# Residual gates moved to the front of GpSimd's queue, two layer norms given to ScalarE, expert weights reordered, the last store halved

## The chip, the cores and the metric

The kernel runs on one core of a Trainium2 chip. The metric is the device time of one execution in microseconds (us), and the time of a kernel is the median of its runs. The engines are PE (TensorE matmul; PEld is its weight load), DVE (VectorE), ACT (ScalarE), POOL (GpSimd) and SP (SyncE, which here only issues DMAs). Each engine works its own instruction list strictly in order, and semaphores join the lists.

## The reference

One transformer block with adaptive layer norm: 2 batch entries of 1024 tokens, 128 features. Six vectors (shift, scale and gate for each half) come from `silu(c) @ wmod`. The two gates `ga` and `gb` keep their sign, and their size is at least 0.25.

```python
h = _layernorm(x) * (1 + ca) + sa
x = x + ga * attention(h)          # 16 heads of 8, softmax over 1024 keys, w_in, w_out with biases
h = _layernorm(x) * (1 + cb) + sb
x = x + gb * experts(h)            # 8 experts of 3 layers, the best 2 per token weighted by the softmax of gate_w
```

## The kernel before

**Tiling.** The 2048 tokens are 16 tiles of 128 (`NT`), in 4 groups of 4 tiles (`GT`, `G`); groups 0 and 1 belong to batch entry 0, groups 2 and 3 (`GB` and `GB + 1`) to entry 1. Attention works on 32 head pairings of 16 pairs, in `ROUNDS` = 32 rounds: a round is one pair of heads and one half of the queries, and has 8 tiles of scores, so there are `STEPS` = 256 of them.

**The score stage.** Each of the 256 steps is one `row_scores` (two matmuls of 48x512, L1050) on PE and one `max_tile` on DVE (a maximum over 128x1024 in PSUM, L755). PE has two pairs of banks for them, so `row_scores(i)` waits until `max_tile(i - 2)` is done (L1046). After every 8 tiles `max_join` (L762) forms the negative row maximum of the round. GpSimd's `split_max` (L421 to L424) parts it into three bf16 numbers, PE's `max_transpose` (L1056) turns them into rows, ACT's `rows_of_max` (L616) copies them, and GpSimd's `shift_rows` (L431) stores them by DMA beside the queries. Only then can `key_scores` of that round (L1068) run, which subtract the maximum within the matmul; ACT takes the exponential (L639), and `attend` (L1082) multiplies with the values. PE runs 18 rows ahead (`AHEAD`): a first loop `for i in range(AHEAD)` holds 18 row scores with the late projections (`project_v` L1004, `project_qk` L995), the transposes of groups 2 and 3 and `gate_rows` (the matmuls of the two gates, L1015). Then 87 turns `j` follow, each with three row scores, six key scores and three attends. The first attend of a round waits on the row maxima of the next round (L1079). From turn `TAIL` = 80 on there are no row scores left, and the turns carry the first steps of the second half: `spread_sums` (L1127), `project_out` (L1135), `xn_transposes` (L984), `gate` (L1148).

**The start.** DVE takes the statistics of the layer norm (`ln_stats`, L733 and L738), GpSimd the reciprocal deviation (`rstd_of`, L405), and DVE normalises (`ln_norm`, L748), for groups 0 and 1 at once, for group 2 ahead of `rest_of(0, 0)` and for group 3 at the end, right in front of `max_tile(0)`. SP and GpSimd each issue 12 small DMAs that stack queries and keys for the first pair of heads (`first_pair`, L255 and L258); the first six of each must land before `row_scores(0)`. GpSimd issues them behind its `rstd_of` work. `residual_gates` (five GpSimd operations over 128x512, L447 to L451) stands behind `shift_rows(0)`, and `residual_input` (L458 to L465) behind `shift_rows(1)`.

**The experts.** 16 visits (8 experts for each batch entry), three layers; PE runs `first_layer` one visit ahead and `last_layer` two behind (`BEHIND`), for two groups `j` each. GpSimd prepares the weights: `split_weights(v)` (L476, L478: two parts in a reduced type) has three buffers and waits on the second layer of visit `v - 3`; `scale_last(v)` (L485: third-layer weights times `gb`) has four and waits on the last layer of visit `v - 4`. Before, `weights(v)` does both for one visit. `split_rows(2)` and `split_rows(3)` (L495, L497) split the inputs of batch entry 1 between visits 5 and 7. SP loads raw weights as soon as the parts before are done (`next_weights`). DVE forms the second part of the first layer (`split_h1`, L818), weighs the second (`weigh`, L826) and does the routing of entry 1 between visits 4 and 6 (`route_logits`, `route_first`, `route_second`, L884 to L911); PE's `gate_transposes(1)` (L1191) waits for it at turn 7. At the end ACT copies a group's sums (`sums_out`, L693), PE turns them back (`turn_back`, L1199), DVE adds the residual (`add_back`, L915) and SP stores (L377).

Of the kernel before, what the change touches and what calls it, by code (L numbers as in the profile page):

```python
# [6 lines left out]
def adaln_block(nc, x, w_in, b_in, w_out, b_out, gate_w, gate_b, w1, b1, w2, b2, w3, b3, c, wmod, b_in_cols, out):  # L7
# [37 lines left out]
    with ctx:  # L45
# [3 lines left out]
        def sem(name):  # L49
# [33 lines left out]
        minus_half = sb("minus_half", [P, NT])  # L83
        xn = sb("xn", [P, 2, GT, E])
# [53 lines left out]
        consts, stacks_set, gates_raw = (  # L138
            sem(s) for s in ("consts", "stacks_set", "gates_raw"))
# [66 lines left out]
        def cwT_bank(g):  # L206

            return (4, 5, 7, 6)[g]

# [75 lines left out]
        def _(sp):  # L285
# [89 lines left out]
            for g in range(G):  # L375
                sp.wait_ge(out_rdy, g + 1)
                sp.dma_start(out_t[:, tiles(g), :], y_out[:, tiles(g), :]).then_inc(out_done, 16)  # L377
            sp.wait_ge(out_done, 16 * G)
# [3 lines left out]
        def _(pool):  # L382
# [169 lines left out]
        def _(act):  # L552
# [51 lines left out]
            for j in range(2):  # L604
                upper_part(GB, j)
            v_by_heads(1)
            act.wait_ge(mod_mm, 3)
            nc.scalar.copy(g_raw[:, :, :, :], ps[:, AV, :].rearrange("p (m b e) -> p m b e", m=2, b=B)).then_inc(gates_raw, 1)
            for j in range(2):
                upper_part(GB + 1, j)  # L610
# [8 lines left out]
            v_by_heads(G - 2)  # L619
            v_by_heads(G - 1)  # L620
# [31 lines left out]
            for j in range(TURNS):  # L652
                if 2 * j < CLUSTERS:
                    exponentials(6 * j, 2)
                if j == 1:
                    rows_of_max(1)
# [3 lines left out]
                if 2 * j < CLUSTERS - 1:  # L660
                    exponentials(6 * j + 2, 1)
                ended(j, (1, 2))
# [55 lines left out]
            sums_out(3)  # L718
# [3 lines left out]
        def _(dve):  # L722
# [594 lines left out]
```

## Time and profile before

| what | value |
|---|---|
| time, median of 3 runs (lowest, highest) | 458.92 us (455.59, 461.57) |
| the profiled execution, its span | 458.01 us, 456.2 us |
| PE busy, DVE busy, ACT busy, POOL busy (share of the span) | 94%, 86%, 79%, 34% |
| mean granted TensorE clock | 0.981 of full speed |
| score stage (first to last `max_tile`) | 21.4 to 331.3 us |
| last store issued | 453.4 us |

The profile is one execution, taken by the hardware profiler. A row of a timeline gives the start in us, the length in us, the engine (with q: its queue, a DMA issue), the source line, the operation, output<-input with shapes, how often, and in square brackets how long the engine sat idle before it and what ended that. A row of windows gives for one stretch the busy time of each engine with the number of instructions, the granted TensorE clock as a share of full speed (1.00 is 2.4 GHz, 0.50 is 1.2 GHz), and the DMA share and GB/s. The chain is the work followed back from the last instruction to what released each step.

### The profile page before, as it was taken

The numbers are of one execution on the slowest core, as the hardware profiler recorded it, in microseconds if no ns is written. First come the engines' busy times: TensorE is split into PE (matmuls) and PEld (weight loads), VectorE is DVE, ScalarE is ACT, GpSimd is POOL, SyncE is SP. The second block draws the span as 40 slices with busy tenths as digits, with TensorE's granted clock in tenths as the row PEclk, the third lists the DMA queues.
The fourth block names the chain that finished last, engine by engine and source line by source line (L and its number), as shares of the span: only waits on it lengthen the run. The fifth ranks groups of instructions, "written<-read, shape, count | busy, mean of one in ns | idle before, by whom it ended". The sixth has DMA issues, their size and how long they took to land.

```text
span 456.2 us, 9992 instructions
## 1 busy us (share of the span) xinstructions
PE 429.8 (94%) x3668; PEld 173.2 (38%) x3668; DVE 394.1 (86%) x523; ACT 358.5 (79%) x552; POOL 157.1 (34%) x318
## 2 busy tenths in 40 slices
PE   8896899999999999989999999999999999899996
PEld 7542222222222222222222222222245466566663
DVE  4999699999999999989999999999945487787474
ACT  1564698989989899878999989999847686678682
POOL 5808877122331212321212112121115143935330
PEclk9999799999999999999999999999979899999999
DMA  6134011203112032130312213120000053326343
GB/s 157 30 45 67 4 23 25 34 13 39 23 26 36 11 38 41 25 54 11 37 36 30 30 19 38 19 30 8 6 4 5 5 161 121 115 85 203 114 142 90
DMA packets 26299, 22.78 MB, mean 50 GB/s; under 512 B 8788, under 2 KB 21114, under 8 KB 26250
## 3 DMA queue, kind: packets, MB, share of 16 engines
q1 hardware_dynamic: 23434, 21.12, 22.9%
q0 software_dynamic: 2528, 0.43, 0.7%
q10 hardware_dynamic: 288, 0.59, 0.5%
q8 instruction: 29, 0.48, 0.4%
q14 instruction: 20, 0.16, 0.1%
HBM read 13.33 MB, written 1.11 MB: 32 GB/s over the span
## 4 chain that ended last, share of the span: by engine, by line
DVE 54%; PE 33%; POOL 5%; issue 4%; ACT 2%; DMA 1%; ACTq 0%; DVEq 0%; POOLq 0%
DVE tile_max L755 47%; PE ps L1082 7%; PE ps L1184 5%; PE ps L1160 4%; PE ps L1170 4%; PE ps L1068 4%; PE ps L1050 3%; PE ps L1127 1%; DVE neg_max L762 1%; POOL xg L465 1%; PE ps L1135 1%; ACT probs L639 1%; DMA x_sb<-in_L_attn_qkv_dram 1%; PE ps L995 1%; PE ps L1181 1%
## 5 line engine op out<-in xcount | busy, mean ns | idle before, releaser
L755 DVE TENSOR_REDUCE tile_max<-ps 128x2 f32<-128x1024 f32 x256 | 295.7, 1214 | 10.2 <-PE ps L1050 10.0
L639 ACT ACTIVATE probs<-ps 128x1024 f32<-128x1024 f32 x341 | 264.7, 808 | 44.2 <-PE ps L1068 39.6
L1082 PE MATMUL ps<-probs,VS 128*9 128x256 f32 x2048 | 145.4, 387 | 0.8 <-ACT max_rows L616 0.8
L1068 PE MATMUL ps<-QS,KS 51*128 51x512 bf16 x512 | 135.8, 386 | 3.6 <-ACT probs L639 1.5
L1050 PE MATMUL ps<-KS,QS 48*128 48x512 bf16 x512 | 119.7, 387 | 9.4 <-DVE tile_max L755 3.8
L1082 PEld LDWEIGHTS ps<-probs,VS 128*9 128x9 f32 x2048 | 39.7, 90 | 81.1 <-issue 52.3
L431 POOL DMA_DIRECT2D QS<-max_rows x64 | 35.6, 558 | 86.8 <-ACT max_rows L616 86.8
L1068 PEld LDWEIGHTS ps<-QS,KS 51*128 51x128 bf16 x512 | 33.7, 94 | 69.5 <-issue 35.7
L1050 PEld LDWEIGHTS ps<-KS,QS 48*128 48x128 bf16 x512 | 25.9, 93 | 74.8 <-DVE tile_max L755 47.5
L421 POOL TENSOR_TENSOR max_parts<-neg_max,zeros 128x8 bf16<-128x8 f32 x32 | 6.3, 197 | 120.7 <-DVE neg_max L762 120.7
L818 DVE TENSOR_TENSOR h_parts<-h1T,h_parts 128x512 fp32r<-128x512 f32 x32 | 24.2, 760 | 19.4 <-ACT h_parts L677 19.4
L1160 PE MATMUL ps<-x_parts,w_parts 128*128 128x512 f32 x96 | 36.4, 488 | 1.8 <-POOL w_parts L478 1.8
L676 ACT ACTIVATE h1T<-ps,b1T 128x512 f32<-128x512 f32 x32 | 22.1, 690 | 19.8 <-PE ps L1160 19.7
L1170 PE MATMUL ps<-h_parts,w_parts 128*128 128x512 f32 x96 | 28.1, 401 | 0.5 <-DVE h_parts L818 0.5
L1160 PEld LDWEIGHTS ps<-x_parts,w_parts 128*128 128x128 f32 x96 | 17.6, 193 | 14.6 <-issue 9.3
L677 ACT ACTIVATE h_parts<-ps,b1T 128x512 fp32r<-128x512 f32 x32 | 21.9, 683 | 0.0
L485 POOL TENSOR_TENSOR w3g<-w3s,gates 128x128 f32<-128x128 f32 x16 | 9.4, 590 | 34.6 <-PE ps L1184 27.1
L1170 PEld LDWEIGHTS ps<-h_parts,w_parts 128*128 128x128 f32 x96 | 17.9, 188 | 5.8 <-issue 1.0
L1184 PE MATMUL ps<-h2T,w3g 128*128 128x512 f32 x32 | 16.8, 605 | 0.0
L1184 PE MATMUL ps<-k_parts,w3g 128*128 128x512 f32 x32 | 15.9, 592 | 0.0
L476 POOL TENSOR_TENSOR w_parts<-w,zeros 128x256 fp32r<-128x256 f32 x16 | 13.0, 810 | 5.8 <-PE ps L1170 5.7
L826 DVE TENSOR_TENSOR k_parts<-k_parts,q_parts 128x512 f32<-128x512 f32 x16 | 13.5, 851 | 0.1
(127 smaller groups left out, 349.4 us busy)
## 6 DMA issues: line engine op xcount, KB each, us to landing
q_parts<-cw_rows_dram SPq DMA_DIRECT2D x16, 512.0 KB, 3.9
w<-in_L_ffn_w_dram SPq DMA_DIRECT2D x32, 64.0 KB, 2.3
attnT<-o_sb SPq DMA_DIRECT2D x126, 8.0 KB
KS<-k_parts SPq DMA_DIRECT2D x30, 48.0 KB
QS<-q_parts SPq DMA_DIRECT2D x30, 48.0 KB
x_sb<-in_L_attn_qkv_dram SPq DMA_DIRECT2D x4, 256.0 KB, 5.3
QS<-max_rows POOLq DMA_DIRECT2D x64, 3.0 KB, 1.9
w3s<-in_L_ffn_w_dram SPq DMA_DIRECT2D x16, 64.0 KB, 1.9
```

Source lines behind the costliest of these rows:

```text
L431: nc.gpsimd.dma_start(QS[row:row + PARTS, slot, half * HALF:(half + 1) * HALF], max_rows[a * PARTS * CH:(a + 1) * PARTS * CH, u % 4, :]).t ...
L639: nc.scalar.activation(probs[:, first % NH:first % NH + wide, :], ps[:, bank:bank + wide, :], ACT.Exp, scale=SCALE).then_inc(probs_rdy, wide)
L676: nc.scalar.activation(h1T[:, at], ps[:, j, :], ACT.Relu, bias=b1T[:, e:e + 1])
L677: nc.scalar.activation(h1_parts[:, 0, at], ps[:, j, :], ACT.Relu, bias=b1T[:, e:e + 1]).then_inc(h1_rdy, 1)
L755: nc.vector.tensor_reduce(tile_max[:, (i // KT) % 4, i % KT, :], ps[:, bank:bank + 2, :], AX.X, ALU.max).then_inc(tile_done, 1)
L818: nc.vector.tensor_tensor(h1_parts[:, 1, at], h1T[:, at], h1_parts[:, 0, at].bitcast(f32), ALU.subtract).then_inc(h1_split, 1)
L1050: ins = mm(ps[:, SMAX0 + 2 * (i % 2) + a, :], QS[r:r + R0, slot, at:at + P], KS[r:r + R0, slot, keys * HALF:(keys + 1) * HALF], start=True ...
L1068: mm(ps[:, ST0 + h % 3, :], KS[r:r + ROWS, slot, kt * P:(kt + 1) * P], QS[r:r + ROWS, slot, half * HALF:(half + 1) * HALF], start=True, st ...
L1082: ins = mm(ps[c * 32:c * 32 + D + 1, AV, 0:QW], VS[:, 2 * n + a, kt, 0:D + 1], probs[:, (2 * i + a) % NH, q * QW:(q + 1) * QW], start=(kt ...
L1160: ins = mm(ps[:, j, :], w12_parts[:, v % 3, wp, 0, :], x_parts[:, sp, cols(g)], start=(n == 0), stop=(n == 2))
L1170: ins = mm(ps[:, 2 + j, :], w12_parts[:, v % 3, wp, 1, :], h1_parts[:, sp, tokens(v, j)], start=(n == 0), stop=(n == 2))
L1184: mm(ps[:, 4 + g, :], w3g[:, v % 4, :], h2(v, j), start=False, stop=(e == NX - 1)).then_inc(h3_mm, 1)
```

## The change

1. **Gates first.** `gate_rows` moves on PE from step 7 of the first loop to right after `modulation`, and loses its wait on all four groups; ACT copies the raw gates after it has normalised group 2; `residual_gates` moves on GpSimd from behind `shift_rows(0)` to in front of `split_max(0)`. `keep_busy` writes bank 0 and falls from 10 to 7 here.
2. **Normalising on ScalarE.** Groups 2 and 3 are normalised by ACT (`normal_rows`: Identity with a scale and a bias per row). GpSimd computes the bias, minus mean times reciprocal deviation, in two small operations behind the last `rstd_of`. On DVE the two `ln_norm` go, and `rest_of` and `lower_part` change order.
3. **The first loop of PE.** The transposes of groups 2 and 3 stand at steps 1 and 4, `project_v` at 2, 3 and 9 to 14, `project_qk` at 5 to 8, `max_transpose(0)` at 10 instead of 12. The bias term of the values is added by DVE at step 14 instead of 16. `max_transpose(1)` and `rows_of_max(1)` move from turn 1 to turn 0.
4. **The seam at turn 80.** `spread_sums(0)` and `(1)` no longer stand together in front of the attends; each stands behind some. `project_out(0)` goes to the end of the turn. Behind the last turn `spread_sums(2)` stands in front of the gate transposes.
5. **Expert weights.** From visit 5 on GpSimd does `split_weights(v)`, then `scale_last(v - 1)`, and `split_rows` behind the pairs of visits 5 and 6.
6. **The last group in halves.** Copy, turn back, addition and store of group 3 in two halves of 256 columns; the second half is stored from ACT's queue.

```diff
             for g in range(G):
                 rstd_of(g, 0)
+            link(nc.gpsimd.tensor_scalar(mean_rstd[:, :], mv[:, GB * GT:, 0], -1.0, None, ALU.mult))
+            pool.wait_ge(ln_rstd, G)
+            nc.gpsimd.tensor_tensor(mean_rstd[:, :], mean_rstd[:, :], rstd[:, GB * GT:], ALU.mult).then_inc(shift_rdy, 1)
             nc.gpsimd.memset(VS[:, :, :, D:D + 1], 1.0).then_inc(stacks_set, 1)
             first_pair(pool, 1)
...
+            residual_gates()
             for u in range(ROUNDS):
                 split_max(u)
                 shift_rows(u)
-                if u == 0:
-                    residual_gates()
...
-            scale_last(4)
-            weights(5)
-            split_rows(GB)
-            weights(6)
-            split_rows(GB + 1)
-            for v in range(7, VISITS):
-                weights(v)
+            for v in range(5, VISITS):
+                split_weights(v)
+                scale_last(v - 1)
+                if v in (5, 6):
+                    split_rows(GB + v - 5)
+            scale_last(VISITS - 1)
...
+            def normal_rows(g):
+
+                act.wait_ge(shift_rdy, 1)
+                act.wait_ge(xnT_mm, g - 1)
+                for t in range(GT):
+                    at = g * GT + t
+                    ins = nc.scalar.activation(xn[:, g % 2, t, :], x_sb[:, at, :], ACT.Identity,
+                                               bias=mean_rstd[:, at - GB * GT:at - GB * GT + 1], scale=rstd[:, at:at + 1])
+                ins.then_inc(xn_rdy, 1)
+
+            normal_rows(GB)
+            act.wait_ge(mod_mm, 3)
+            nc.scalar.copy(g_raw[:, :, :, :], ps[:, AV, :].rearrange("p (m b e) -> p m b e", m=2, b=B)).then_inc(gates_raw, 1)
             modulate(GB, 0, GATE, 0, 1)
+            normal_rows(GB + 1)
             v_by_heads(0)
             modulate(GB + 1, 0, AV, 0, 1)
...
-            sums_out(3)
+            act.wait_ge(h3_mm, 2 * VISITS)
+            for n in range(2):
+                nc.scalar.copy(hT[:, last_cols(n)], ps[:, 3 + G, n * W // 2:(n + 1) * W // 2]).then_inc(accT_rdy, 1)
+            act.wait_ge(out_rdy, G + 1)
+            act.dma_start(out_t[:, half_tiles(1), :], y_out[:, half_tiles(1), :]).then_inc(out_done, 16)
...
-            ln_norm(x_sb, 2, 0)
             rest_of(0, 0)
             rest_of(0, 1)
-            for n in range(2 * GB):
-                lower_part(n // 2, n % 2)
-                if n + 2 < 2 * GB:
-                    rest_of((n + 2) // 2, n % 2)
+            lower_part(0, 0)
+            lower_part(0, 1)
+            rest_of(1, 0)
             modulation(slice(2, 6), 2, 1)
-            ln_norm(x_sb, 3, 0)
+            rest_of(1, 1)
+            lower_part(1, 0)
+            lower_part(1, 1)
...
             modulation(range(2, 6), 1)
-            xn_transposes(GB, 0, GATE)
-            keep_busy(10)
+            gate_rows()
+            keep_busy(7)
...
                 row_scores(i, 0)
...
+                if i == 1:
+                    xn_transposes(GB, 0, GATE)
+                if i in (2, 3):
+                    project_v(2 * i - 4)
+                    project_v(2 * i - 3)
+                if i == 4:
+                    pe.wait_ge(gates_raw, 1)
                     xn_transposes(GB + 1, 0, AV)
+                if 5 <= i < 9:
+                    project_qk(GB + (i - 5) // 2, (i - 5) % 2)
+                if i == 10:
                     max_transpose(0)
+                if 9 <= i < 15:
+                    project_v(2 * i - 14)
+                    project_v(2 * i - 13)
...
-                if j == 1:
-                    max_transpose(1)
-                if j == TAIL:
-                    pe.wait_ge(tile_done, STEPS)
-                    spread_sums(0)
-                    spread_sums(1)
                 attends(j, 0)
                 if 2 * j < CLUSTERS - 1:
                     key_scores(6 * j + 2)
                 attends(j, 1)
+                if j == TAIL:
+                    pe.wait_ge(tile_done, STEPS)
+                    spread_sums(0)
                 if j < TAIL:
                     row_scores(AHEAD + 3 * j, 0)
+                if j == 0:
+                    max_transpose(1)
...
             pe.wait_ge(probs_rdy, 2 * STEPS)
+            spread_sums(GB)
             pe.wait_ge(o_rdy, ROUNDS)
             gate_transposes(0)
-            spread_sums(GB)
```

## Rows read from the trace of the kernel before

**Rows 1.** The page's part 5, the costliest group: count, busy, mean ns, idle before.
```profile
L755 DVE TENSOR_REDUCE tile_max<-ps 128x2 f32<-128x1024 f32 x256 | 295.7, 1214 | 10.2 <-PE ps L1050 10.0
```

**Rows 2.** Timeline of DVE from 21 to 54 us.
```profile
21.41 3.48 DVE L755 TENSOR_REDUCE tile_max<-ps 128x2 f32<-128x1024 f32 x3
...
30.58 0.17 DVE L762 TENSOR_REDUCE neg_max<-tile_max 128x8 f32<-128x16 f32 x1
...
44.33 2.35 DVE L755 TENSOR_REDUCE tile_max<-ps 128x2 f32<-128x1024 f32 x2 [0.49 <-PE ps L1050]
50.01 3.65 DVE L755 TENSOR_REDUCE tile_max<-ps 128x2 f32<-128x1024 f32 x3 [3.33 <-PE ps L1050]
```

**Rows 3.** Timeline of POOL from 14 to 60 us.
```profile
18.61 1.67 POOL L258 DMA_DIRECT2D KS<-k_parts  x3
...
21.07 1.73 POOL L255 DMA_DIRECT2D QS<-q_parts  x3
...
30.84 0.20 POOL L421 TENSOR_TENSOR max_parts<-neg_max,zeros 128x8 bf16<-128x8 f32 x1 [8.05 <-DVE neg_max L762]
...
37.12 2.00 POOL L447 TENSOR_SCALAR g_sgn<-g_raw 128x512 f32<-128x512 f32 x1
...
43.72 1.26 POOL L451 TENSOR_TENSOR gates<-g_abs,g_sgn 128x512 f32<-128x512 f32 x1
```

**Rows 4.** Timeline of PE from 20 to 50 us.
```profile
20.74 0.39 PE L1050 MATMUL ps<-KS,QS 48*128 48x512 bf16 x2 [2.09 <-DMA KS<-k_parts]
...
41.77 0.59 PE L1068 MATMUL ps<-QS,KS 51*128 51x512 bf16 x3 [1.34 <-DVE bout_bc L855]
...
46.03 0.28 PE L1056 MATMUL ps<-ident_bf,max_parts 128*24 128x128 bf16 x1 [0.35 <-POOL max_parts L424]
```

**Rows 5.** Windows: PE, PEld, DVE, ACT, POOL busy, granted clock, DMA share, GB/s.
```profile
18.60:20.80 2.20, 0.11 (x3) 0.09 (x2) 2.08 (x7) 1.30 (x2) 2.02 (x5) 1.00 0.37 58
...
40.30:43.70 3.40, 1.28 (x11) 0.35 (x9) 3.40 (x4) 1.43 (x2) 3.16 (x3) 0.97 0.43 89
43.70:50.20 6.50, 5.36 (x31) 1.29 (x27) 2.68 (x4) 3.35 (x6) 4.80 (x10) 0.50 0.29 32
...
333.80:340.60 6.80, 6.80 (x43) 3.56 (x42) 1.21 (x2) 2.00 (x4) 0.99 (x2) 0.51 0.01 2
```

**Rows 6.** Timeline of PE at the seam, at 332 us.
```profile
332.47 2.71 PE L1127 MATMUL ps<-rsum,head_cols 64*128 64x128 f32 x16 [0.61 <-DVE rsum L835]
```

**Rows 7.** The chain that ended last, from 335 to 365 us (start, length).
```profile
335.18 1.82 PE ps L1082 x16
...
339.02 1.78 PE ps L1135 x8
...
341.34 0.98 PE ps L1082 x16
...
342.64 1.09 PE ps L1135 x8
...
363.80 1.10 PE ps L1127 x8
```

**Rows 8.** Timeline of PE in the expert visits.
```profile
366.27 0.96 PE L1170 MATMUL ps<-h_parts,w_parts 128*128 128x512 f32 x3 [0.49 <-DVE h_parts L818]
...
399.31 0.99 PE L1160 MATMUL ps<-x_parts,w_parts 128*128 128x512 f32 x3 [1.79 <-POOL w_parts L478]
...
406.73 1.04 PE L1191 MATMUL ps<-ident,cw 128*8 128x128 f32 x8 [0.38 <-DVE cw L911]
```

**Rows 9.** Timeline of DVE in the expert visits: one `weigh` beside `split_rows`, one without.
```profile
395.87 1.78 DVE L826 TENSOR_TENSOR h2T<-h2T,q_parts 128x512 f32<-128x512 f32 x1
...
403.00 0.68 DVE L826 TENSOR_TENSOR h2T<-h2T,q_parts 128x512 f32<-128x512 f32 x1
```

**Rows 10.** The four stores of L377, 256 KB each, from issue to landing.
```profile
L377 SPq DMA_DIRECT2D out_dram<-xg x4: 372/403/505, 442.1 to 453.4; - x4
...
DMA to landing us min/median/max: 2.4/3.3/4.7
```

More of the change, by code:

```diff
@@ L137, in adaln_block @@
         win_in, wmod_in, c_in, bias_in, late_in = (sem(s) for s in ("win_in", "wmod_in", "c_in", "bias_in", "late_in"))
[L138 to L139 removed]
+        consts, stacks_set, gates_raw, shift_rdy = (
+            sem(s) for s in ("consts", "stacks_set", "gates_raw", "shift_rdy"))
         exp_c, silu_rdy, mod_mm, mod_rdy, gates_rdy, wout_rdy, xg_rdy = (
@@ L208, in cwT_bank, with half_tiles, last_cols @@
             return (4, 5, 7, 6)[g]
+        def half_tiles(n):
+            at = (G - 1) * GT + n * GT // 2
+            return slice(at, at + GT // 2)
+        def last_cols(n):
+            at = (G - 1) * W + n * W // 2
+            return slice(at, at + W // 2)
         def tiles_of(b):
@@ L374, in _ @@
                     next_weights(v + 3)
-            for g in range(G):
+            for g in range(G - 1):
                 sp.wait_ge(out_rdy, g + 1)
                 sp.dma_start(out_t[:, tiles(g), :], y_out[:, tiles(g), :]).then_inc(out_done, 16)
-            sp.wait_ge(out_done, 16 * G)
+            sp.wait_ge(out_rdy, G)
+            sp.dma_start(out_t[:, half_tiles(0), :], y_out[:, half_tiles(0), :]).then_inc(out_done, 16)
+            sp.wait_ge(out_done, 16 * (G + 1))
         @block.gpsimd
@@ L600, in _ @@
                     upper_part((n + 2) // 2, n % 2)
+            def normal_rows(g):
[9 more added lines that the diff above has]
+            nc.scalar.copy(g_raw[:, :, :, :], ps[:, AV, :].rearrange("p (m b e) -> p m b e", m=2, b=B)).then_inc(gates_raw, 1)
             modulate(GB, 0, GATE, 0, 1)
+            normal_rows(GB + 1)
             v_by_heads(0)
             modulate(GB + 1, 0, AV, 0, 1)
[L604 to L610, printed above, removed]
+            for n in range(2 * GB):
+                upper_part(GB + n // 2, n % 2)
             def rows_of_max(u):
@@ L618, in _ @@
             rows_of_max(0)
-            v_by_heads(G - 2)
-            v_by_heads(G - 1)
+            for g in range(1, G):
+                v_by_heads(g)
             def output(u):
@@ L954, in _ @@
             add_back(2)
-            add_back(3)
+            for n in range(2):
+                dve.wait_ge(back_mm, G + n)
+                nc.vector.tensor_tensor(y_out[:, half_tiles(n), :],
+                                        ps[:, n, 0:W // 2].rearrange("p (t e) -> p t e", t=GT // 2),
+                                        x2[:, half_tiles(n), :], ALU.add).then_inc(out_rdy, 1)
         @block.tensor
@@ L964, in keep_busy @@
                 for _ in range(times):
-                    mm(ps[:, AV, 0:P], ident[:, :], ident[:, :], start=True, stop=True)
+                    mm(ps[:, 0, 0:P], ident[:, :], ident[:, :], start=True, stop=True)
             def modulation(parts, bank):
@@ L1137, in project_out @@
                 ins.then_inc(y_mm, 1)
-            def attends(j, slot):
-                for i in ATTENDS.get(7 * j + slot, []):
-                    attend(i)
             def gate(g):
@@ L1238, in _ @@
                 if j == TAIL:
-                    project_out(0)
+                    spread_sums(1)
                 if j == TAIL + 2:
@@ L1249, in _ @@
                 attends(j, 5)
+                if j == TAIL:
+                    project_out(0)
                 if AHEAD + 3 * j + 2 < STEPS:
@@ L1283, in _ @@
             turn_back(2)
-            turn_back(3)
+            for n in range(2):
+                pe.wait_ge(accT_rdy, G + n)
+                for t in range(GT // 2):
+                    at = ((G - 1) * GT + n * GT // 2 + t) * P
+                    ins = tr(ps[:, n, t * P:(t + 1) * P], hT[:, at:at + P], ident[:, :])
+                ins.then_inc(back_mm, 1)
 _INS = ["L0_attn_qkv", "L0_attn_w_in", "L0_attn_b_in", "L0_attn_w_out", "L0_attn_b_out", "L0_ffn_gate_w",
```

28 lines of the change are left out of this document (4 added, 24 removed).

## The prediction, made before the change was run

> **What bounds the kernel now.** I read the costliest groups first: DVE's 256 maxima take 1.214 us each, 295.7 us in all, and DVE stood idle 10 us in front of them, nearly all of it waiting for PE's row scores [rows 1]. So two thirds of the span is DVE's, and in its steady part no edit here touches the rate. What can be won is DVE's idle time, the start, and what follows the last maximum, where PE leads.
>
> The timeline of DVE puts the idle time in one place: 0.49 us at 43.8 and 3.33 us before 50.01 [rows 2], of the 10 us. To see whose fault it is I went from there to POOL and PE. GpSimd works on the residual gates from 37.12 to 44.98 us [rows 3], so the split of round 1's maximum, which comes about a round after 30.58 [rows 2], near 40, begins only when they end; PE's transpose for it waits on GpSimd and starts at 46.03 [rows 4], ACT copies, the first attend waits for that copy, and the row scores queue behind the attend. PE also waited 1.34 us at 41.77 for DVE's bias addition [rows 4]. The windows show what follows: PE had been busy 1.28 of 3.40 us, and then the granted clock is 0.50 (1.2 GHz) for 6.5 us, in which DVE is busy only 2.68 us [rows 5].
>
> The same picture stands at the seam. PE waits 0.61 us for DVE's reciprocals, the two spreads take 2.71 us [rows 6], and then the clock is 0.51 for 6.8 us [rows 5], with attends that take 1.82 us where the same number takes 0.98 later [rows 7].
>
> **The parts.** All sums are against the profiled execution, 458.01 us (span 456.2), which lies 0.9 below the median of 458.92 and inside the runs' spread.
>
> *Start.* DVE had normalised group 3 right up to 21.41, while the first row scores were done at 20.74 + 0.39 = 21.13 [rows 2, 4]. Without the two `ln_norm` DVE is free about 1.3 us earlier. But row scores 0 wait for a DMA [rows 4], and GpSimd's sixth DMA, issued from 18.61 [rows 3], cannot come earlier: in its queue, in front of the DMAs, stand two new operations on 128x8, near 0.20 us each [rows 3] with a gap, some 0.5 us. So what is late next is GpSimd's queue, not DVE. ACT's eight normalising activations lie behind its parts of q and k and in front of the first transpose at step 1; they cost the path nothing as long as that transpose is fed. Gain 0.1 us; bounds: 1.3 gained if the DMA lands with SP's, 0.5 lost.
>
> *Gates first.* GpSimd has issued its last starting DMA at 21.07 + 1.73 = 22.8; the gates take 44.98 - 37.12 = 7.86 us, so they end near 30.7, when the maximum of round 0 comes at 30.58 [rows 2, 3]. Round 0's split is not held up, and round 1's begins at once. `max_transpose(0)` at step 10 comes about when PE would issue row scores 10; it and the later `project_v`, which each wait on ACT's copy of the group before, cost DVE up to half a us near step 14. Moving the bias addition takes PE's 1.34 us, which DVE did not feel. Gone are 0.49 + 3.33 us [rows 2], if the clock no longer falls there; I expect that, since PE's 3.4 us of near idleness go too. Gain 3.8; bounds: 0.5, if the clock falls all the same, since in the low stretch DVE lost 6.50 - 2.68 = 3.8 us [rows 5], and 4.3.
>
> *Seam.* In front of the spreads now stand attends that PE can do at once, so the 0.61 us [rows 6] go. Two spreads cost 2 x 1.10 = 2.20 us at full clock, so 0.51 of 2.71 goes [rows 6, 7]. If the clock holds, three attends save (1.82 - 0.98) / 2 = 0.42 each, 1.26, and a `project_out` 1.78 - 1.09 = 0.69 [rows 7]. Sum 3.07, and everything behind is shifted as a whole, because DVE's residual, norm and routing hang on `project_out`, which moves with PE. Gain 3.1; bounds 0.6 (the wait alone) and 4.0 (0.6 and half of the 6.8 us at the low clock [rows 5]). Behind the last turn the spread of group 2 goes ahead of the gate transposes, so DVE has `normalise(2)` behind it when the second layer's input comes; the wait of 0.49 us [rows 8] goes. Gain 0.5; bounds 0 and 1.0, since ACT's gate columns come later by the length of a spread.
>
> *Expert weights.* PE waits 1.79 us for the weights of visit 7 [rows 8], because GpSimd splits group 3's rows in front of them. In the new order `split_weights(7)` no longer waits behind `scale_last(5)` and `scale_last(6)`, which wait on last layers; GpSimd runs ahead by about a turn and that wait goes. But DVE is next: PE waits on its routing at 406.73 already [rows 8]. DVE gets faster only as far as GpSimd's row splits stop running beside it: one `weigh` takes 1.78 us beside them and 0.68 without [rows 9]. With the split of group 3's rows done some 4.7 us earlier, in front of a stretch where DVE waits for ACT, I take 1.7; bounds 0 (DVE as long as before) and 2.9 (1.79 + 1.10). The steady visits 8 to 15 are PE's and keep their length.
>
> *End.* The chain of copy, transposes and addition is two instructions deeper but half as long each; DVE still has to add group 2 first, so it ends about when it did. The stores of 256 KB land 2.4 us after issue at best [rows 10]. Half of one lands no later: gain 0.3; bounds 0 and 0.8. The Trainium skill (DMA: Bandwidth & Descriptors, Issuing engines are not separate DMA queues) says that starting DMAs on several engines saves only the time to issue them; by it the gain would be one issue, 0.40 us [rows 10], and the time 0.1 us lower.
>
> Sum: 0.1 + 3.8 + 3.1 + 0.5 + 1.7 + 0.3 = 9.5, so 458.0 - 9.5 = 448.5 us. Two per cent of 458.92, about what a measurement of this kernel can tell from no change, is 9.2: the line is at 449.7, and the forecast lies just beyond it.
>
> **Rivals.**
>
> *The clock falls all the same at one of the two places.* For it: the attends and the spreads have few columns or few rows, and the clock also fell at places where PE had not been wholly idle [rows 5]. Against: in 18.60 to 20.80 PE was busy 0.11 of 2.20 us and the clock stayed at 1.00 [rows 5], so not every gap costs it. At the seam it takes back 3.1 - 0.6 = 2.5, at the start 3.8 - 0.5 = 3.3: 451 to 452 us; at both, 454.3. The Trainium skill (TensorE: Matmul & The Clock Gate, What's actually happening) has the low clock as the default, which only activity lifts; by it the gap at 18.60 speaks for this rival in a run where it falls less luckily. Chance 0.20.
>
> *The expert visits give nothing, DVE being the bound there.* GpSimd does the same splits, and they stretch whatever DVE does beside them [rows 9]. Then 1.7 is missing: 450.2. The Trainium skill (GPSIMD Engine Reference, Specifications) states that GpSimd and VectorE share their SBUF interfaces and contend where VectorE has two SBUF inputs; by it the moved work only stretches another `weigh`. The trace agrees with it: 1.78 against 0.68 us [rows 9]. Chance 0.10.
>
> *The gates are not first after all.* If ACT's copy or GpSimd's operations run late, the split of round 0, its transpose at step 10 and with it every row score wait; each us beyond about 31.7 us is a us of DVE. Stretched like the `weigh` by half, 3.9 us more: some 3 us lost, 451.5. Chance 0.05.
>
> *Slower: the clock is low through the first 18 steps.* PE's gap in front of step 0 stays (2.1 us), the stage now holds `gate_rows` and all of `project_v` in a new order, and at 1.2 GHz PE can't feed DVE: in the low stretch DVE lost 3.82 of 6.50 us, 0.59 of the time [rows 5]. Over the 20 us of these steps that is 11.8 us, 448.5 + 11.8 = 460.3. It decides from some 17 us of low clock on, where the loss reaches the whole gain. Against it is that the same gap cost nothing before [rows 5]. Chance 0.04.
>
> *Better:* the bounds add where they are independent, and the clock holds in the tail too: 445 to 446. Chance 0.06.
>
> **How the numbers follow.** The forecast has 0.55, with its own range 446 to 451. Of it some seven in ten lie below 449.7; with the better case that gives 0.47 for faster by over 2%. The rest of it, the clock, the visits and the gates make 0.49 for within 2%; slower is 0.04. The range of 445.5 to 453.5 takes in the forecast, the single clock fall, the idle visits and the late gates, and leaves out both falls together, the slow stage and the far end of the better case.
>
> **What would show it.** The changed kernel's trace should have no DVE wait over 1 us between 22 and 60 us; the gates on GpSimd from about 23 to 31; a granted clock of 1.00 from 40 to 50 and after the last maximum; attends at the seam of 0.98 for 16 matmuls; no wait of L1160 on GpSimd's weights, and the gate transposes of entry 1 about 2 us nearer to the end of the score stage than the 75.5 us of before (331.3 to 406.7, beyond the seam's own 3.6). First row scores still near 20.8, set by GpSimd's DMAs. Wrong would be: a clock of 0.50 at either place, a new wait of row scores on `v_rdy` or the transposed maximum, or DVE as long as before in the visits.

## The result, and the profile after

The changed kernel takes 452.4 us (median of 18 runs, 448.19 to 457.37), the kernel before 457.79 us beside it: a ratio of 0.990 (0.987 to 0.993). That is inside the range of 445.5 to 453.5 and within 2%, but 3.9 us above the forecast of 448.5. The profiled execution took 452.0 us (span 450.1). Ratios here leave out the slow runs, those over 1.5% above the fastest of the same kernel; medians are over all runs.

The stages of the two profiled executions, each read from the starts of the rows that end it (us):

| stage | before | after | gain | forecast |
|---|---|---|---|---|
| start to the maximum of round 0 | 30.58 | 30.40 | 0.18 | 0.1 |
| round 0 to round 3 | 32.83 | 31.01 | 1.82 | 3.8 |
| round 3 to round 31 | 267.89 | 266.34 | 1.55 | 0 |
| last maximum to the gate transposes of entry 0 | 31.47 | 30.80 | 0.67 | 3.1 |
| from there to the first second layer | 3.50 | 1.57 | 1.93 | 0.5 |
| from there to the gate transposes of entry 1 | 40.46 | 40.48 | -0.02 | 1.7 |
| from there to the end of the last addition | 46.68 | 46.51 | 0.17 | 0.3 |
| sum | 453.41 | 447.11 | 6.30 | 9.5 |

DVE's idle time in front of the maxima fell from the 10.2 us of [rows 1] to 7.8 (part 5 of the page):

```profile
L782 DVE TENSOR_REDUCE tile_max<-ps 128x2 f32<-128x1024 f32 x256 | 295.7, 1216 | 7.8 <-PE ps L1079 7.7
```

The timeline of DVE shows where the rest stands:

```profile
21.23 9.14 DVE L782 TENSOR_REDUCE tile_max<-ps 128x2 f32<-128x1024 f32 x8 [1.04 <-PE ps L1079]
30.40 0.17 DVE L789 TENSOR_REDUCE neg_max<-tile_max 128x8 f32<-128x16 f32 x1
...
38.40 1.22 DVE L782 TENSOR_REDUCE tile_max<-ps 128x2 f32<-128x1024 f32 x1 [0.47 <-PE ps L1079]
40.98 0.17 DVE L789 TENSOR_REDUCE neg_max<-tile_max 128x8 f32<-128x16 f32 x1
...
48.48 3.49 DVE L782 TENSOR_REDUCE tile_max<-ps 128x2 f32<-128x1024 f32 x3 [1.67 <-PE ps L1079]
```

The 3.33 us of [rows 2] have become 1.67, and a new wait of 0.47 (with 0.24 at 35.57) makes round 1 end 0.97 us later than before. GpSimd did what was forecast (its timeline, against [rows 3]): the gates run from 22.80 to 30.70 and the split of round 0 follows at once.

```profile
22.80 2.03 POOL L463 TENSOR_SCALAR g_sgn<-g_raw 128x512 f32<-128x512 f32 x1
...
29.43 1.27 POOL L467 TENSOR_TENSOR gates<-g_abs,g_sgn 128x512 f32<-128x512 f32 x1
30.66 0.20 POOL L437 TENSOR_TENSOR max_parts<-neg_max,zeros 128x8 bf16<-128x8 f32 x1
```

PE's timeline has the reason for the new wait: PE stands idle twice until ScalarE has copied the values, in front of projections of v behind which the next row scores queue.

```profile
20.80 0.61 PE L1079 MATMUL ps<-KS,QS 48*128 48x512 bf16 x4 [1.78 <-DMA KS<-k_parts]
...
34.52 0.68 PE L1034 MATMUL ps<-w_in_sb,hT 128*128 128x128 f32 x4 [0.63 <-ACT VS L583]
...
37.13 0.68 PE L1034 MATMUL ps<-w_in_sb,hT 128*128 128x128 f32 x4 [0.63 <-ACT VS L583]
...
41.01 0.39 PE L1079 MATMUL ps<-KS,QS 48*128 48x512 bf16 x2 [0.85 <-DVE tile_max L782]
```

And the windows (columns as in [rows 5]) show that the clock fell all the same: in the first rounds where it fell before, and behind the last maximum later than at the seam of [rows 5]:

```profile
36.00:41.00 5.00, 3.08 (x20) 1.68 (x18) 4.50 (x6) 1.55 (x8) 0.00 (x0) 1.00 0.36 46
42.00:48.00 6.00, 5.60 (x32) 1.41 (x33) 4.81 (x5) 3.99 (x6) 4.28 (x6) 0.50 0.41 63
346.00:354.00 8.00, 8.00 (x43) 2.56 (x36) 4.92 (x21) 3.27 (x5) 0.29 (x1) 0.50 0.02 3
```

At the seam itself, up to 336 us, the wait for DVE's reciprocals is gone and the clock is not low; sixteen matmuls of an attend take 1.05 us there. Behind the gate matmuls, at about 345 us, they take 1.89 (timeline of PE):

```profile
328.25 1.05 PE L1111 MATMUL ps<-probs,VS 128*9 128x256 f32 x16
...
343.24 1.06 PE L1165 MATMUL ps<-gate_wT,hT 128*128 128x8 f32 x8
344.23 0.39 PE L1097 MATMUL ps<-QS,KS 51*128 51x512 bf16 x2
344.55 1.21 PE L1165 MATMUL ps<-gate_wT,hT 128*128 128x8 f32 x8
...
347.62 1.89 PE L1111 MATMUL ps<-probs,VS 128*9 128x256 f32 x16
```

The low stretches of the two profiled executions add up to the same, about 17 us, and the mean granted clock is 0.981 in both. The same holds over the runs: the median of the mean clock is 0.981 for the 18 runs of the changed kernel, and 0.981 for the 59 runs of the kernel before that were taken beside the experiments. At 0.981 the changed kernel takes 451.4 to 452.7 us (6 runs) and the kernel before 456.3 to 458.3 (18 runs). So at the same clock the change is worth some 4 us; the higher clock that was forecast on top of that did not come.

### The profile page after: what moved, and what is told of

The parts are those of the page before. It is cut to its first block, busy times and chain, and to the rows that moved or that the text cites. A ratio compares the mean times of both kernels' runs of the same rounds, so it can differ in the third digit from the quotient of the medians.

```text
span 450.1 us, 9986 instructions
## 1 busy us (share of the span) xinstructions
PE 428.8 (95%) x3662; PEld 172.0 (38%) x3662; DVE 393.8 (88%) x516; ACT 361.5 (80%) x561; POOL 159.3 (35%) x320
## 4 chain that ended last, share of the span: by engine, by line
DVE 56%; PE 31%; POOL 4%; issue 4%; ACT 2%; DMA 1%; DVEq 0%; ACTq 0%; POOLq 0%
DVE tile_max L782 49%; PE ps L1111 7%; PE ps L1201 5%; PE ps L1097 4%; PE ps L1177 4%; PE ps L1187 3%; PE ps L1079 3%; DVE xn L775 1%; DVE neg_max L789 1%; DMA x_sb<-in_L_attn_qkv_dram 1%; POOL rstd L418 1%; PE ps L1025 1%; DVE stats L760 1%; DVE h2T L852 1%; ACT probs L662 1%
## 5 line engine op out<-in xcount | busy, mean ns | idle before, releaser
L1097 PE MATMUL ps<-QS,KS 51*128 51x512 bf16 x512 | 137.3, 389 | 1.5 <-ACT probs L662 0.7
L844 DVE TENSOR_TENSOR h_parts<-h1T,h_parts 128x512 fp32r<-128x512 f32 x32 | 23.0, 723 | 17.7 <-ACT h_parts L700 17.7
L1177 PE MATMUL ps<-x_parts,w_parts 128*128 128x512 f32 x96 | 37.8, 504 | 0.0
L492 POOL TENSOR_TENSOR w_parts<-w,zeros 128x256 fp32r<-128x256 f32 x16 | 10.8, 672 | 25.4 <-PE ps L1187 22.3
L852 DVE TENSOR_TENSOR k_parts<-k_parts,q_parts 128x512 f32<-128x512 f32 x16 | 15.7, 990 | 0.1
L494 POOL TENSOR_TENSOR w_parts<-w,w_parts 128x256 fp32r<-128x256 f32 x16 | 15.3, 955 | 1.3
```

The source lines that it names most:

```text
L844: nc.vector.tensor_tensor(h1_parts[:, 1, at], h1T[:, at], h1_parts[:, 0, at].bitcast(f32), ALU.subtract).then_inc(h1_split, 1)
L1097: mm(ps[:, ST0 + h % 3, :], KS[r:r + ROWS, slot, kt * P:(kt + 1) * P], QS[r:r + ROWS, slot, half * HALF:(half + 1) * HALF], start=True, st ...
L1177: ins = mm(ps[:, j, :], w12_parts[:, v % 3, wp, 0, :], x_parts[:, sp, cols(g)], start=(n == 0), stop=(n == 2))
```

## The experiments

The theory after the result: the change moves work as foreseen, but the clock still falls, at places that differ from one execution to the next, and that is where the missing part of the forecast went. Rivals: the new waits on ScalarE's copies, contention in the visits, and parts that are worth nothing at any clock. No kernel here leaves out any computation; "idle work" is matmuls whose output nobody reads.

**1. Idle work at steps 15 to 18 (changed kernel).**

```diff
+                if i in (15, 16):
+                    keep_early(i - 13)
...
+                if j == 0:
+                    keep_early(1)
```

> The changed kernel with six idle matmuls of 128 columns (0.34 us each) on PE, whose output nobody reads: two behind row scores 15, three behind row scores 16, one ahead of row scores 18. Theory (the clock that falls at 41.7 us takes back the gain of the early gates): the granted clock is 1.00 from 41 to 49, DVE's wait of 1.67 us at 48.48 goes, the maximum of round 2 comes about 1.7 us earlier than 52.00, time 450.3. Rival (DVE waits there because round 1 itself is late, whatever the clock): the clock is 1.00 but round 2 still comes within 0.3 us of 52.0 and the time stays at 452. Third case: the idle matmuls do not hold the clock, it is 0.50 for some 6 us as before, and the time is 452 to 452.5.

451.84 us (5 runs, 449.13 to 453.64), ratio 0.990 (0.986 to 0.994): no faster than the change, where 450.3 was expected. The windows and DVE's timeline say why:

```profile
24.00:32.00 8.00, 8.00 (x20) 2.96 (x18) 5.61 (x5) 3.25 (x9) 6.51 (x5) 0.50 0.36 48
41.00:49.00 8.00, 6.99 (x45) 3.93 (x45) 7.50 (x9) 3.95 (x10) 1.90 (x7) 1.00 0.32 50
```

```profile
30.23 1.23 DVE L782 TENSOR_REDUCE tile_max<-ps 128x2 f32<-128x1024 f32 x1 [1.32 <-PE ps L1084]
32.78 1.23 DVE L782 TENSOR_REDUCE tile_max<-ps 128x2 f32<-128x1024 f32 x1 [1.32 <-PE ps L1084]
```

From 41 to 49 the clock held, and from the maximum of round 1 to that of round 2 it took 9.32 us in place of 11.02: the 1.7 us of the theory. But this execution had a fall that the profile of the change did not show, from 23 to 34 us, and round 0 ended at 34.03. The tail (what follows the last maximum), untouched, stayed at 1.00.

**2. The gate matmuls spread, and 3. wide idle matmuls beside them (changed kernel).**

```diff
+                if j == TAIL + 3:
+                    gate_half(0, 0)
                 attends(j, 0)
...
-                    gate(0)
+                    gate_half(0, 1)
...
-                    gate(1)
+                    gate_half(1, 0)
...
                 attends(j, 4)
+                if j == TAIL + 3:
+                    gate_half(1, 1)
```

```diff
                 for half in range(2):
                     gate_half(g, half)
+                    if g < GB:
+                        mm(ps[:, 3, :], ident_bf[:, :], KS[:, 0, 0:HALF], start=True, stop=True)
```

> The changed kernel with the sixteen gate matmuls of 8 columns behind the score stage in four parts, put between key scores and attends, in place of two stretches of 1.1 us that follow each other closely. Theory (the clock falls at 345.4 us because these two stretches leave TensorE nearly without work though it is shown as busy): the clock stays at 1.00 from 345 to 356, sixteen matmuls of an attend take 1.05 us and not 1.89, the last attend ends 2 to 4 us sooner after the last maximum (29.8 us in the changed kernel), time 449. Rival (the fall belongs to the whole stretch, not to the gates): the clock is 0.50 for some 10 us again and the time stays at 452.

> The changed kernel with one idle bf16 matmul of 512 columns (0.21 us) behind each half of the two gate stretches, four in all, whose output nobody reads; the gates stay where they are. Theory (the narrow gate matmuls let the clock fall): clock 1.00 from 345 to 356, 0.85 us paid for the idle work, some 3 us won, time 450. Rival (the fall belongs to the whole stretch): 0.50 again, time 452.9.

Spread: 452.84 us (4 runs, 448.32 to 456.96), 0.988 (0.982 to 0.994), where 449 was expected. Wide: 449.39 us (6 runs, 448.46 to 455.16), 0.982 (0.979 to 0.986), where 450 was expected. In both profiles the tail is at 1.00, and from the last maximum to the gate transposes of entry 0 it took 27.02 and 27.57 us instead of 30.80. Yet the first experiment had the same tail at 1.00 and 26.83 us with the gates untouched, so this does not show that the gates are the cause. Both had the early fall too, as the wide one's window shows, and round 0 ended at 34.68 and 35.38:

```profile
23.00:35.00 12.00, 11.67 (x30) 4.71 (x30) 7.91 (x7) 6.40 (x14) 7.72 (x6) 0.50 0.37 50
```

In front of the first row scores PE had stood idle for 2.39, 2.83 and 2.85 us in experiments 1, 2 and 3, and 1.78 in the profile of the change. The row of experiment 3 (timeline of PE):

```profile
21.22 0.81 PE L1079 MATMUL ps<-KS,QS 48*128 48x512 bf16 x4 [2.85 <-DMA KS<-k_parts]
```

**4. The kernel before, with the weights of visit 3 scaled later.**

```diff
-                if u == 16:
+                if u == 18:
                     scale_last(3)
```

> The kernel BEFORE with one edit: GpSimd scales the last-layer weights of visit 3 in round 18 and not in round 16, so that it no longer waits for their transfer between two rounds of maxima. Theory (1.6 us of the 6.1 us between the two profiled executions is this transfer's landing, 3.8 us after issue before and 2.2 after, and not the change's doing): the wait of DVE of 2.04 us at 202.05 goes, later rounds come 1.6 to 2.0 us earlier, time 456.0 against 457.8. Rival (the long landing was a chance of that execution and the wait is mostly 0.4 us in the kernel before too): time 457.4, within 0.5 us of before.

456.23 us (10 runs), ratio 0.998 (0.995 to 1.002): no difference that can be measured, as the rival has it. The wait is gone where it was (9.41 us from round 17 to 18; before 11.45, after 9.82). What GpSimd had waited for there is the landing of one DMA, in the kernel before 3.8 us after its issue at 195.92, in the changed one 2.2 us after its issue at 193.96 (timelines of GpSimd):

```profile
199.75 0.45 POOL L485 TENSOR_TENSOR w3g<-w3s,gates 128x128 f32<-128x128 f32 x1 [7.59 <-DMA w3s<-in_L_ffn_w_dram]
```

```profile
196.16 0.45 POOL L501 TENSOR_TENSOR w3g<-w3s,gates 128x128 f32<-128x128 f32 x1 [5.96 <-DMA w3s<-in_L_ffn_w_dram]
```

In the four kernels of experiments 1, 2, 3 and 5, which kept the place, the same distance is 10.94, 10.02, 9.96 and 11.29 us. So the 1.55 us between rounds 3 and 31 lie within what one unchanged place gives from execution to execution. The interval leaves room for 2 us; how often the kernel before has the long wait stays open.

**5. More idle work ahead of the first row scores (changed kernel), and 6. all of it together, the scaling in round 18 included.**

```diff
             gate_rows()
-            keep_busy(7)
+            keep_busy(14)
```

> The changed kernel with fourteen and not seven idle matmuls (0.25 us each) on PE behind the residual gates' matmuls, in front of the first row scores. Theory (PE stood idle there for 2.39, 2.83 and 2.85 us in the three profiled executions in which the clock then fell to 0.50 from 22 to 33 us and the first round ended at 34.0 to 35.4, and for 1.78 us in the one where it stayed at 1.00 and the round ended at 30.40): the gap is under 1.2 us, the clock is 1.00 from 20 to 36, the first round ends by 31, and the time is 450.5, with a narrower spread than 448 to 457. Rival (the fall comes from what steps 1 to 6 hold, not from the gap): 0.50 again somewhere from 22 to 33, the first round at 34 or later, time 452.

> The changed kernel with all of it together: fourteen idle matmuls ahead of the first row scores, the six of 128 columns at steps 15 to 18, the four of 512 columns beside the gates, and the scaling of visit 3's last-layer weights in round 18 in place of 16. Theory (three falls of the clock, each of which comes in some executions and not in others, stand between the forecast and the median): mean granted clock 0.995 or more in nearly every run, time 446.5 to 448 with a spread of about 2 us. Rival (the idle work costs what it saves, or the clock falls at other places): time 449.5 to 452, clock near 0.985.

Experiment 5: 451.37 us (4 runs, 449.06 to 457.02), 0.985 (0.980 to 0.991); the narrower spread that was expected did not come. PE's timeline has the gap at 1.25 us, and the windows the clock at 1.00 from 22 to 33 and, with the gates as the change has them, in the tail; it fell from 42 to 49, where this kernel has no idle work.

```profile
21.18 0.61 PE L1079 MATMUL ps<-KS,QS 48*128 48x512 bf16 x4 [1.25 <-DMA KS<-k_parts]
```

```profile
22.00:33.00 11.00, 10.16 (x46) 4.19 (x44) 10.83 (x11) 8.77 (x18) 9.53 (x12) 1.00 0.34 48
42.00:48.00 6.00, 5.48 (x31) 1.26 (x32) 5.18 (x5) 4.25 (x6) 4.21 (x8) 0.50 0.35 42
345.00:356.00 11.00, 10.67 (x103) 5.29 (x103) 5.30 (x21) 7.54 (x14) 3.29 (x4) 1.00 0.02 5
```

Experiment 6: 448.44 us (6 runs, 447.10 to 451.82), 0.981 (0.977 to 0.985). A mean clock of 0.995 was expected in nearly every run; two of the six have it, two more 0.994. The profiled run was the slowest, and its clock fell at a third place, right behind the two waits for ScalarE's copies (PE, then DVE):

```profile
34.80 0.68 PE L1034 MATMUL ps<-w_in_sb,hT 128*128 128x128 f32 x4 [0.64 <-ACT VS L583]
...
37.40 1.20 PE L1034 MATMUL ps<-w_in_sb,hT 128*128 128x128 f32 x4 [0.63 <-ACT VS L583]
```

```profile
39.60 1.23 DVE L782 TENSOR_REDUCE tile_max<-ps 128x2 f32<-128x1024 f32 x1 [1.40 <-PE ps L1084]
```

**7. Idle work in those two waits as well, and from there 8. gates and seam undone, 9. visits and end undone.**

```diff
+                if t == 0 and g >= GB:
+                    pe.wait_ge(q_hi, G)
+                    keep_early(2, ST0)
                 if t == 0 and g >= 1:
                     pe.wait_ge(v_rdy, g)
```

Experiment 8 puts `residual_gates` behind `shift_rows(0)` again, both `spread_sums` ahead of `attends(j, 0)`, `project_out(0)` and `spread_sums(GB)` at their old places. Experiment 9 has GpSimd's old list from visit 4 on and `sums_out(3)`, `turn_back(3)`, `add_back(3)` and one store.

> The kernel with all idle work together, and two more idle matmuls of 128 columns (0.68 us) in each of the two places where PE waits 0.63 us for ScalarE's copies of v, at steps 11 and 13. Theory (the fall at 37 us in the profiled execution of the kernel before this one began in these two waits): no stretch at 0.50 between 20 and 56 us, mean clock 0.994 or more in nearly all runs, time 447 to 448. Rival (the fall comes from the small matmuls of that stretch whatever stands in the gaps): falls there as often as before, time 448.4 with runs up to 452.

> The same, with two parts of the change undone: the residual gates are computed behind the first round's shift, as in the kernel before, and the seam has its old order (both spreads in front of the attends, the spread of group 2 behind the gate transposes). Forecast: 3.8 us of the gates and 3.6 of the seam are lost again, 455. Theory A (both gains are the clock's, and the idle work holds it): from the maximum of round 1 to that of round 2 9.3 to 10 us, from the last maximum to the gate transposes of entry 0 28.2 us against 27.56 (only the wait of 0.61 us returns), time 449. Theory B (the chain behind the late gates costs time of itself): from round 1 to round 2 12 us or more with the clock at 1.00 in front of it; at the seam a stretch at 0.50 of 3 to 7 us and 30 us or more, time 453 to 455.

> The same, with two other parts undone: GpSimd's old order among the expert visits, and the last group copied, turned, added and stored whole. Forecast: 1.7 us of the visits and 0.3 of the end are lost again. From the gate transposes of entry 0 to those of entry 1 the changed kernel takes 42.05 us, from those to the end of the last addition 46.5. Theory (the visits gain nothing, since DVE's normalisation of group 3 beside GpSimd's row splits takes back 1.14 us of it, and the halves give 0.1 to 0.2): 42.0 to 42.4 and 46.6 to 46.7, time within 0.5 us of the kernel with the idle work. Forecast's case: 43.7 and 46.8, time 2 us more.

Experiment 7: 447.91 us (6 runs, 447.07 to 451.11), 0.985 (0.980 to 0.990). Experiment 8: 452.84 us (10 runs, 449.2 to 456.02), 0.993 (0.989 to 0.998). Experiment 9: 447.39 us (4 runs, 446.84 to 451.34), 0.985 (0.978 to 0.993). All three profiles have the clock at 1.00 from 20 to 440 us, so their stages compare without it. In what follows seven, eight and nine are these three. Here is what seven has (windows):

```profile
20.00:56.00 36.00, 32.95 (x232) 14.65 (x231) 33.34 (x33) 25.05 (x53) 24.25 (x38) 1.00 0.28 41
326.00:358.00 32.00, 31.06 (x287) 17.21 (x288) 18.22 (x59) 23.25 (x37) 10.73 (x17) 1.00 0.03 7
```

- *Gates.* From round 1 to round 3: 18.85 us with them first, 19.69 with them late. At full clock the move is worth 0.84 us in the new first loop, which no experiment undoes.
- *Seam.* From the last maximum to the gate transposes: 27.56 and 27.57. At full clock the new order is worth nothing.
- *Spread of group 2.* From the gate transposes to the first second layer: 1.58 and 3.50, that is 1.92, of which 1.43 is left at the gate transposes of entry 1 (42.04 and 43.47). In the old order PE waits again (timeline of eight, as in [rows 8]):

```profile
357.80 0.96 PE L1205 MATMUL ps<-h_parts,w_parts 128*128 128x512 f32 x3 [0.48 <-DVE h_parts L845]
```

- *Visits.* Between the two gate transposes 42.04 and 42.48: 0.44. Nine has the wait of PE for weights back, 1.78 us, but waits less for DVE. The waits of nine, then those of seven (timelines of PE):

```profile
373.18 0.66 PE L1005 MATMUL ps<-ident,xn 128*128 128x128 f32 x4 [0.17 <-DVE xn L770]
...
388.63 0.95 PE L1185 MATMUL ps<-x_parts,w_parts 128*128 128x512 f32 x3 [1.78 <-POOL w_parts L492]
...
396.02 1.04 PE L1216 MATMUL ps<-ident,cw 128*8 128x128 f32 x8 [0.40 <-DVE cw L932]
```

```profile
373.97 0.65 PE L1014 MATMUL ps<-ident,xn 128*128 128x128 f32 x4 [0.83 <-DVE xn L775]
...
395.72 1.04 PE L1225 MATMUL ps<-ident,cw 128*8 128x128 f32 x8 [1.35 <-DVE cw L937]
```

The first wait of each is for DVE's normalisation of group 3, here of nine and then of seven (timelines of DVE):

```profile
370.99 2.13 DVE L770 TENSOR_SCALAR xn<-x_sb,mv,rstd 128x128 f32<-128x128 f32 x4 [0.39 <-issue]
```

```profile
371.12 2.80 DVE L775 TENSOR_SCALAR xn<-x_sb,mv,rstd 128x128 f32<-128x128 f32 x4 [0.39 <-issue]
```

- *End.* 46.52 and 46.70: 0.18.

Between runs at a clock of 1.00, eight takes 449.2 us against 447.1 and nine 447.4. That is 2 us for gates, seam and the spread of group 2 together, and 0.3 for visits and end. But the median of eight is 4.9 us higher, nearer to theory B, though its profile is that of theory A: six of its ten runs have a mean clock below 0.99, and of seven's six only one. This suggests that in the old order the clock falls more often; with so few runs it is not shown.

**10. Two banks for v, gates spread, idle work at the start (changed kernel), and 11. the kernel before with idle work.**

```diff
+        def v_bank(g):
+
+            return ST0 if g == 2 else GATE
...
-                if t == 0 and g >= 1:
+                if t == 0 and g == 1:
                     pe.wait_ge(v_rdy, g)
+                if t == 0 and g == 2:
+                    pe.wait_ge(q_hi, G)
+                if t == 0 and g == 3:
+                    pe.wait_ge(v_rdy, g - 1)
-                ins = mm(ps[:, GATE, t * P
+                ins = mm(ps[:, v_bank(g), t * P
```

> The changed kernel with fourteen idle matmuls ahead of the first row scores, the six at steps 15 to 18, the gate matmuls in four parts between key scores and attends in place of the four idle matmuls beside them, the weights of visit 3 scaled in round 18, and group 2 of v projected into another PSUM bank, so that PE no longer waits for ScalarE's copies at steps 11 and 13. Theory (the change's new order of the projections of v costs 1.03 us, since from the maximum of round 0 to that of round 1 it takes 10.46 and not 9.43 us; the four idle matmuls cost 0.73, 27.56 against 26.83 us from the last maximum to the gate transposes): 9.45 and 27.0 us, time 445.5 where the clock holds. Rival (the waits for the copies are filled by waits for DVE's maxima instead): 10.4, time 446.6.

> The kernel BEFORE with the same idle work: six more idle matmuls ahead of the first row scores, six at steps 15 to 18, four of 512 columns beside the gates, and the weights of visit 3 scaled in round 18. Theory (at an equal clock the change itself is worth 2 to 3 us: 1.4 by the spread of group 2, 0.6 to 0.8 by the gates, 0.6 by visits and end): 449.5 to 450 in the runs whose clock holds, 2 to 3 more than the changed kernel with the idle work, and a median of 452 to 455 since the seam and the late gates still let it fall in some. Rival (the change's order is worth more than 5 us at any clock): 452.5 or more in the runs at 0.995 and above.

Experiment 10: 445.8 us (6 runs, 445.21 to 449.74), ratio 0.980 (0.975 to 0.986): by its median the fastest kernel of the study. From round 0 to round 1 it takes 9.68 us (theory 9.45, 10.46 without the second bank), the tail 27.02. So the second bank gives 0.78, not 1.03; the 0.25 that is left over the 9.43 of before is the bias addition on DVE (0.28 us), which the change moved from the next stretch into this one. In DVE's timeline from 20 to 66 us a single row shows a wait, that of the first maximum:

```profile
21.14 9.14 DVE L786 TENSOR_REDUCE tile_max<-ps 128x2 f32<-128x1024 f32 x8 [1.06 <-PE ps L1092]
```

Experiment 11: 455.14 us (12 runs, 451.74 to 458.0), 0.997 (0.993 to 1.002). Idle work alone gives the kernel before nothing that can be measured. In the profile the clock fell from 45 to 57 and at the seam, and DVE waits as in [rows 2]; that these waits are too long for six matmuls is likely, but not shown:

```profile
49.60 1.23 DVE L755 TENSOR_REDUCE tile_max<-ps 128x2 f32<-128x1024 f32 x1 [3.05 <-PE ps L1055]
```

Its two runs at 0.995 and 0.996 took 451.74 and 453.24 us: more than the 449.5 to 450 of the theory, on average at the rival's border. At equal clock (0.992 to 0.996) it is 3 to 4.6 us behind the 448.6 and 448.7 of seven. About 2.3 of that are the parts measured by eight and nine; where the rest is, no run isolates. Two parts of the change, the normalising on ScalarE and the new first loop of PE, were undone in no experiment.

Where the clock fell, by profiled execution (us):

| kernel | before 37 | 37 to 57 | behind the last maximum |
|---|---|---|---|
| before; before with later scaling | no; no | 43-51; 41-52 | 333-341, 354-358; 331-339, 352-360 |
| before with idle work | no | 45-57 | 332-340 |
| changed | no | 41-49 | 345-356 |
| 1; 2; 3 | 23-34; 22-33; 21-36 | no; 46-54; 48-56 | no; no; no |
| 5 (idle work at the first row scores) | no | 42-49 | no |
| 6 | no | 37-51 | no |
| 7; 8; 9; 10 | no | no | no |

## Why the prediction was right, and where it was wrong

**The clock is the step that failed.** The prediction gave 0.55 to a clock that holds at both places once the waits are gone, and 0.20 to one that falls again at one of them (451 to 452 us). The median of 452.4 lies near the second. In the profile it fell at both stages, which the rival priced at 454.3 us; the execution got 452.0, mainly because the gates still gave 1.82 us and not the 0.5 of that rival, and because 1.55 came with a DMA's landing. That the total stayed in the range is partly luck: gates, seam and visits gave 6.1 us less than forecast, and about half of it was made up by the spread (1.43 more) and that landing, which no term foresaw. The 18 runs follow the mean clock: 448.19 us at 0.992, 451.4 to 452.7 at 0.981, 453.4 to 454.1 at 0.977. Only the run that fell least, at 448.19, reaches the forecast of 448.5. One sum of the prediction does not come out: seven tenths of 0.55 and the 0.06 of the better case are 0.445, where it has 0.47 for faster by over 2%.

**Gates first: 3.8 forecast, 1.82 measured.** The mechanism came as told (gates 22.80 to 30.70, no split held up, [rows 3]). Two terms were mis-sized. The waits for the v copies, put at up to half a us, cost 0.78 (10.46 against 9.68 with a second bank). And of the 3.8 only 0.84 belongs to the place of the gates at full clock; the rest hung on the low clock of [rows 5], as far as the runs show. The clock fell there in all four profiles of the change's order without idle work at steps 15 to 18, and in one of the five with it (experiment 6). The waits for ScalarE's copies are the wait on `v_rdy` that the prediction named as a sign against it.

**Seam: 3.1 forecast, 0.67 measured.** Up to 336 us the gain was there, 3.99 us: no wait for the reciprocals, no low clock, where all three profiles of the kernel before and its variants fell ([rows 5] for the first). It was lost again at 345 us, behind the gate matmuls of the experts, which no term of the prediction priced. Two of those three profiles fell behind them too, and the trace of the kernel before had it (timeline of PE):

```profile
352.08 1.06 PE L1148 MATMUL ps<-gate_wT,hT 128*128 128x8 f32 x8
...
354.16 1.89 PE L1082 MATMUL ps<-probs,VS 128*9 128x256 f32 x16
```

With the clock held, the stage is 4.64 us shorter than before (26.83 against 31.47): the upper bound of 4.0 was too low, and all of it is the clock's, as experiment 8 shows, where the old order takes 27.57 with 0.73 of idle work in it. Why the tail falls in one execution and not in another with the same rows there, experiments 1 and 5, is open.

**Spread of group 2: 0.5 forecast, 1.92 measured**, above its upper bound of 1.0. The prediction counted the wait of 0.49 [rows 8] and not that the whole spread of 1.1 us [rows 7] leaves the stretch in which PE waits for DVE.

**Visits: 1.7 forecast, 0.44 measured by experiment 9.** The wait of [rows 8] is gone, as told. But the rival that had DVE as the bound was right in its mechanism: GpSimd's splits of weights and of group 2's rows now run beside DVE's normalisation of group 3, which takes 2.80 us (2.13 in the old order, experiment 9), PE waits 0.83 for it, and the routing releases PE 1.35 late where it was 0.40. The gain is what is left between the two. In the table above the visits have -0.02, because 0.49 of the spread's 1.92 is lost again in them; the two terms together, 2.2 forecast, came to 1.91. From the last maximum to the gate transposes of entry 1 it takes 72.85 us (75.43 before), where 69.8 was forecast; the tail's clock, 4.0 us (30.80 against 26.83), is more than the difference.

**Start and end.** 0.18 against 0.1: the DMA of the keys still sets the first row scores, with DVE idle 1.04 us. End 0.17 against 0.3: the last addition ended earlier by that, while from the last store's issue to the end of the span it took 3.0 us (450.1 less 447.13) against 2.8 before (456.2 less 453.4). The half store gained nothing. The Trainium skill (DMA: Bandwidth & Descriptors, Issuing engines are not separate DMA queues) says that starting DMAs from several engines saves only the time to start them. By it the second queue would gain an estimated 0.40 us, one issue [rows 10]; the trace does not show it.

**The slower rival** had the right mechanism and the wrong price and chance. Behind the gap ahead of the first row scores the clock did fall in the first steps, in three of the four profiles of that start without more idle work; the fall cost 3.6 to 5.0 us at round 0 and not 11.8, because it lasted 10 to 14 us. The chance of 0.04 was for losing the whole gain; for a fall there it was far too low. In the kernel before, gaps of 1.63 and 2.09 us [rows 4] brought none, and with the longer idle work gaps of 0.24 to 1.25 brought none in six. The Trainium skill (TensorE: Matmul & The Clock Gate, What's actually happening) has the low clock as the default which activity lifts. At the first row scores the traces agree, with falls behind gaps of 2.39 to 2.85 us and none behind the shorter ones. The fall at 345 us, with PE shown busy in all of 8.00 us, has no such gap in front of it, and its cause stays open.

**Not foreseen:** 1.55 us in the steady rounds, where the forecast had nothing; by experiment 4 it goes with one DMA's landing, at a place that the change leaves as it was.

## What to carry to other kernels

A gain that is to come from the clock is a chance and not a sum: price the order of work at full clock (here 0.84 us and nothing, where 3.8 and 3.1 were forecast) and the clock apart, with a probability for each place, from several profiles, since the one profile of the change missed the early fall that the next three with the same start had. Where a wait is removed, look at what the freed engine now runs beside. Try idle matmuls in the short gaps that remain: with them, a second bank for v, the gate matmuls spread and one weight scaled later the time goes from 452.4 to 445.8 us. In the kernel before, where waits of 3 us remain, they gave nothing.

## What was not expected of the hardware

The clock fell with PE shown busy throughout, behind 16 matmuls of 8 columns (about 345 us in the changed kernel), and in experiments 1 and 5 it did not fall behind the same rows. The same DMA of 64 KB landed 2.2 or 3.8 us after its issue from one execution to the next, and that alone moved DVE's stage by up to 2 us. A DVE normalisation of four 128x128 tiles took 1.09 us at the end of the score stage, 1.51 for group 2, and 2.80 for group 3 beside GpSimd's splits (experiment 7).
